# Two graph layers over one 8192 x 8192 matrix: another order of the blocks, and ScalarE's copies in batches

## The edit

The blocks after phase 1 stand in one list. Rows of phase 2 come one after another (rows 2 to 7 no longer in pairs), with blocks of phase 3 between them; the ends of two rows or columns lie four blocks or more apart. The accumulators and the rows that they wait for follow the new order. The 16 moves come in four batches of four, three units apart, and the scaling and normalization in two halves, two and three units apart; offsets behind them change accordingly.

```diff
+BY_ROW_ENDS = [(2, 0, 4), (2, 1, 4), (2, 0, 5), (2, 1, 5), (2, 0, 6), (2, 0, 7)]
+BY_ROW_ENDS += [(2, 2, 2), (2, 1, 6), (2, 2, 3), (2, 1, 7)] + [(2, 2, J) for J in range(4, 8)]
+BY_ROW_ENDS += [(3, 0, 0)] + [(2, 3, J) for J in range(3, 8)]
+BY_ROW_ENDS += [(3, 1, 0), (3, 0, 1)] + [(2, 4, J) for J in range(4, 8)]
+BY_ROW_ENDS += [(3, 1, 1), (3, 0, 2), (3, 1, 2)] + [(2, 5, J) for J in range(5, 8)]
+BY_ROW_ENDS += [(3, 0, 3), (3, 1, 3), (2, 6, 6), (3, 0, 4), (3, 1, 4), (2, 6, 7)]
+BY_ROW_ENDS += [(3, 2, 0), (3, 2, 1), (3, 2, 2), (3, 0, 5), (3, 1, 5), (2, 7, 7)]
+BY_ROW_ENDS += [(3, 2, J) for J in range(3, 6)] + [(3, 0, 6), (3, 1, 6), (3, 2, 6)]
+BY_ROW_ENDS += [(3, 3, 0), (3, 3, 1), (3, 3, 2), (3, 0, 7)] + [(3, 3, J) for J in range(3, 7)] + [(3, 1, 7)]
+BY_ROW_ENDS += [(3, 4, J) for J in range(4)] + [(3, 2, 7)]
+BY_ROW_ENDS += [(3, 4, 4), (3, 4, 5), (3, 4, 6), (3, 5, 0), (3, 3, 7)]
+BY_ROW_ENDS += [(3, 5, J) for J in range(1, 5)] + [(3, 4, 7), (3, 5, 5), (3, 5, 6)]
+BY_ROW_ENDS += [(3, 6, J) for J in range(3)] + [(3, 5, 7)] + [(3, 6, J) for J in range(3, 8)]
+BY_ROW_ENDS += [(3, 7, J) for J in range(8)]
...
-    groups += [(2, (r,), k, False) for k in range(NC - 4, NC - 1) for r in (0, 1)]
-    groups += [(2, (0,), NC - 1, False), (2, (1,), NC - 1, False)]
-    for I in range(2, NC, 2):
-        groups.append((2, (I,), I, False))
-        groups += [(2, (r,), J, False) for J in range(I + 1, NC - 1) for r in (I, I + 1)]
-        groups += [(2, (I,), NC - 1, False), (2, (I + 1,), NC - 1, False)]
-        if I == NC - 4:
-            groups += [(3, (0,), J, False) for J in range(I)]
-    groups += [(3, (1,), J, False) for J in range(NC - 4)]
-    groups += [(3, (c,), J, False) for J in range(NC - 4, NC - 1) for c in (0, 1)]
-    groups += [(3, (0,), NC - 1, False), (3, (1,), NC - 1, False)]
-    return groups + [(3, (c,), J, False) for c in range(2, NC) for J in range(NC)]
+    return groups + [(phase, (I,), J, False) for phase, I, J in BY_ROW_ENDS]
...
-        KEEP, SIDE_SQUARE, SIDE_MOVE, FOLD = 12, 14, 17, 35
+        KEEP, SIDE_SQUARE, SIDE_MOVE, FOLD = 12, 14, 17, 29
...
-        SCALE_MSG, ADD = 28, {2: 14, 3: 31}
+        SCALE_MSG, ADD = 22, {2: 14, 3: 26}
...
-        ROUND, LOWER = NORM[2] + 3, NORM[2] + 4
-        STORE = NORM[3] + 13
+        ROUND, LOWER = NORM[2] + 5, NORM[2] + 6
+        STORE = NORM[3] + 16
...
-        LAST_HALVES = ends[1, NC - 1] + 38
+        LAST_HALVES = ends[1, NC - 1] + 32
...
-                    r = due(1, n, SIDE_MOVE + k)
+                    r = due(1, n, SIDE_MOVE + k // SQUARES * 3)
...
-                    r = due(3, n, MOVE + k)
+                    r = due(3, n, MOVE + k // SQUARES * 3)
...
-                    scale_msg(r)
+                    scale_msg(r, range(HALF))
+                r = due(3, n, SCALE_MSG + 2)
+                if r is not None:
+                    scale_msg(r, range(HALF, UNITS)).then_inc(msg_scaled, 1)
...
-                    r = due(kind, n, after + 1)
+                    r = due(kind, n, after + 3)
```

More of the change, by code:

```diff
@@ L216, in by_tile @@
             return acc[q][:, :, :].rearrange("p h (t f) -> p (h t) f", f=P)
-        ACC = {2: (0, 1, 2, 3, 0, 1, 3, 0), 3: (2, 1, 3, 0, 2, 1, 3, 0)}
-        SUMMED_FOR = {(2, 4): 1, (2, 5): 2, (2, 6): 4, (2, 7): 5, (3, 0): 3, (3, 1): 6, (3, 2): 7, (3, 3): 8}
+        ACC = {2: (0, 1, 2, 3, 2, 3, 2, 2), 3: (0, 1, 3, 2, 0, 1, 3, 2)}
+        SUMMED_FOR = {(2, 4): 3, (2, 5): 4, (2, 6): 5, (2, 7): 7, (3, 0): 1, (3, 1): 2, (3, 2): 6, (3, 3): 8}
         def main_of(phase, I):
@@ L458, in move, with scale_msg @@
                                       by_square(source)[a * SQUARE:(a + 1) * SQUARE, :, b, :], ACT.Copy)
-            def scale_msg(c):
+            def scale_msg(c, tiles):
                 act.wait_ge(deg_step, 6)
                 act.wait_ge(moved, c + 1)
-                for t in range(UNITS):
+                for t in tiles:
                     mine = msgs[c % 2][:, t * P:(t + 1) * P]
@@ L466, in scale_msg @@
                     done = act.activation(mine, mine, ACT.Copy, scale=inv_deg[:, at:at + 1])
-                done.then_inc(msg_scaled, 1)
+                return done
             def norm_rows(e, tiles):
```

## What the kernel has to compute

```python
def _L0(x, d_list, adj, weight, filt, bias):      # N = 8192, 128 features
    scale = jnp.sum(d_list * filt * d_list, axis=0)
    return adj @ (scale[:, None] * (adj @ (x @ weight))) + bias
def _L1(X, H):
    msg = jnp.matmul(H.T, X)
    inv_deg = 1.0 / H.sum(axis=0)
    inv_deg = jnp.where(jnp.isinf(inv_deg), 0.0, inv_deg)
    return msg * inv_deg[:, None]
x = _layernorm(x + _L0(x, d_list, adj, weight, filt, bias))
x = _layernorm(x + _L1(x, adj))
```

## Baseline

| what | value |
|---|---|
| time, median of 3 (lowest to highest) | 2139.78 us (2139.68 to 2139.94) |
| the profiled execution: its time, its span | 2140.21 us, 2138.4 us |
| TensorE busy (matmul) | 2118.2 us, 99% |
| VectorE busy | 1737.1 us, 81% |
| ScalarE busy | 1655.0 us, 77% |
| GpSimd busy | 100.1 us, 5% |
| loaded and stored | 698.79 MB, 327 GB/s |

### One profiled run, no edit

The page is one execution under the profiler, slowest core; times in us unless marked ns, Lnnn a source line. Parts: engine busy times, 40 slices in busy tenths (PEclk is TensorE's granted clock), DMA queues, the critical chain, the costliest instruction groups (busy, mean ns, idle before and its releaser), DMA issues.

```text
span 2138.4 us, 26115 instructions
## 1 busy us (share of the span) xinstructions
PE 2118.2 (99%) x9416; PEld 1751.4 (82%) x9416; DVE 1737.1 (81%) x1797; ACT 1655.0 (77%) x2428; POOL 100.1 (5%) x24
## 2 busy tenths in 40 slices
PE   8999999999999999999999999999999999999998
PEld 6888888888888888888888888888887888888886
DVE  7988786877675765876759899999988988988987
ACT  7887787776574754865658787887879898898996
POOL 0000000000000000000000101011001020210202
PEclk9999999999999999999999999999999999999999
DMA  9999787887776776788779999999999999999996
GB/s 385 410 409 374 253 310 251 280 294 236 265 254 210 237 223 193 256 280 274 270 240 386 375 384 372 386 374 372 387 385 358 395 393 398 386 393 397 386 396 245
DMA packets 199537, 698.79 MB, mean 327 GB/s; under 512 B 20720, under 2 KB 38512, under 8 KB 192368
## 3 DMA queue, kind: packets, MB, share of 16 engines
q1 hardware_dynamic: 198832, 696.86, 89.7%
q10 hardware_dynamic: 576, 0.26, 0.0%
HBM read 692.85 MB, written 4.19 MB: 326 GB/s over the span
## 4 chain that ended last, share of the span: by engine, by line
PE 97%; DVE 1%; ACT 1%; DMA 0%; issue 0%; SPq 0%; POOLq 0%; POOL 0%; ACTq 0%; DVEq 0%
PE acc L804 96%; DVE raw_r L695 1%; PE acc L765 1%; DMA raw<-AT 0%; PE acc L774 0%; ACT hi L492 0%; DVE stats L605 0%; PE acc L861 0%; DVE below L600 0%; ACT w_hi L466 0%; ACT w_hi L457 0%; PE acc L864 0%; ACT hi L489 0%; DVE below L635 0%; POOLq L160 0%
## 5 line engine op out<-in xcount | busy, mean ns | idle before, releaser
L695 DVE TENSOR_TENSOR raw_r<-raw,hi 128x1024 fp32r<-128x1024 f32 x1312 | 1544.3, 1220 | 203.1 <-ACT hi L492 126.1
L492 ACT ACTIVATE hi<-raw 128x1024 fp32r<-128x1024 f32 x800 | 826.3, 1057 | 170.1 <-DMA raw<-A 74.7
L489 ACT ACTIVATE hi<-raw 128x1024 fp32r<-128x1024 f32 x512 | 536.6, 1051 | 54.4 <-DMA raw<-AT 34.5
L804 PE MATMUL acc<-raw_r,feats_r 128*128 128x512 f32 x1704 | 525.6, 390 | 1.6 <-DVE raw_r L695 1.6
L804 PE MATMUL acc<-hi,feats_r 128*128 128x512 f32 x1704 | 525.7, 390 | 0.9 <-ACT hi L492 0.9
L804 PE MATMUL acc<-hi,y_r 128*128 128x512 f32 x1704 | 524.8, 389 | 0.0
L804 PE MATMUL acc<-hi,w_hi_r 128*128 128x512 f32 x1360 | 393.3, 390 | 8.4 <-ACT hi L489 8.4
L804 PE MATMUL acc<-raw_r,w_hi_r 128*128 128x512 f32 x1360 | 392.5, 390 | 0.5 <-DVE raw_r L695 0.3
L804 PE MATMUL acc<-hi,w_lo_r 128*128 128x512 f32 x1360 | 392.1, 390 | 0.0
L804 PEld LDWEIGHTS acc<-raw_r,feats_r 128*128 128x128 f32 x1704 | 319.0, 188 | 71.0 <-DVE raw_r L695 5.5
L804 PEld LDWEIGHTS acc<-hi,y_r 128*128 128x128 f32 x1704 | 319.9, 188 | 66.6
(11 more groups left out here) (72 smaller groups left out, 349.3 us busy)
## 6 DMA issues: line engine op xcount, KB each, us to landing
raw<-AT SPq DMA_DIRECT2D x690, 512.0 KB, 5.0
raw<-A SPq DMA_DIRECT2D x512, 512.0 KB, 5.6
raw<-AT SPq DMA_DIRECT2D x55, 1024.0 KB, 10.9
feats<-x SPq DMA_DIRECT2D x16, 256.0 KB, 11.1
out<-below SPq DMA_DIRECT2D x7, 512.0 KB, 6.6
below<-x SPq DMA_DIRECT2D x1, 512.0 KB, 7.0
out<-below SPq DMA_DIRECT2D x2, 256.0 KB, 2.3
below<-d ACTq DMA_DIRECT2D x1, 96.0 KB, 4.4
```

The lines of the kernel that those rows point to most:

```text
L489: act.activation(slot(hi, n, HI_RING), slot(raw, n, RAW_RING), ACT.Copy, accum_out=deg_parts[:, unit.row, at:at + 1]).then_inc(hi_ready, 1)
L492: act.activation(slot(hi, n, HI_RING), slot(raw, n, RAW_RING), ACT.Copy).then_inc(hi_ready, 1)
L695: dve.tensor_tensor(slot(lo, n, RAW_RING), slot(raw, n, RAW_RING), slot(hi, n, HI_RING).bitcast(F32), ALU.subtract).then_inc(lo_ready, 1)
L804: done = pe.matmul(acc[into][:, h, :], w, tile[:, h * BANK:(h + 1) * BANK], start=start, stop=False, skip_group_check=True)
```

## Measured

The edit hardly moved the run time (+0.18%).

| what | before | after |
|---|---|---|
| time, median of 20 | 2139.76 us | 2143.55 us (2142.72 to 2144.86) |
| ratio, 95% interval | | 1.0018 (1.0011 to 1.0025) |
| the profiled execution: time, span | 2140.21 us, 2138.4 us | 2143.08 us, 2141.3 us |
| TensorE, VectorE, ScalarE busy | 2118.2, 1737.1, 1655.0 us | 2121.2, 1731.7, 1642.1 us |

What follows compares the result with a forecast made beforehand. TensorE was taken to bound the kernel where the change acts. From 2139.8 us, 4.9 us of stall saved and 1 us of new stalls added gave 2135.9 us, range 2133.8 to 2141.0 us.

Steps and rivals of the forecast that it cites:

- The stall of 4.9 us at the common end of columns 0 and 1: Phase 3, 1620 to 1680 us: TensorE falls 22 matmuls short, 4.9 us; pulling the two ends five blocks apart should remove it.
- ScalarE has 11 us free in 40 units and a column wants 12.4 us: Phase 3: 0.28 us left per unit beside the large copy; moves, scalings and normalizations leave ScalarE just about full for some 250 us.
- 1 us of new stalls: Phase 3 column ends five or six blocks apart: ScalarE's lead should carry most of the extra load; 1 us allowed as cost.
- The normalization of one column falls on the moves of the next: Phase 3, ScalarE: with column ends closer together, one column's normalization meets the next one's moves; covered by the 1 us allowed.
- The other side: Phase 3: deficits of 1 to 3 us add up over five columns, TensorE waits some 7 us, 2142 us; no chance of its own.
- Four moves back to back take somewhat less: ScalarE in phase 3: a column's 12.4 us, with moves at 0.41 us each, shrinks somewhat where four run back to back.

## Looking back

### Why the prediction was wrong

**The main cause.** In the changed kernel five columns of phase 3 end 40 units after the column before them, and TensorE then loses 35 matmuls, 7.8 us in all, more than the 4.9 us saved. ScalarE runs some units ahead of TensorE; that is its lead. At such an end it has to normalize the old column (3.3 us) among the moves of the new one, and it idles for VectorE's turned squares, 2.1 to 2.6 us at the three ends that cost most. With its moves and scalings that takes 8.8 us of its lead behind column 2 (the time up to the end of the scaling, less 1.361 us of TensorE for each unit copied in it), and it has some 6.6 us: that is the lead lost less TensorE's stall in three kernels (6.6, 6.8, 6.6 us), and 6.5 us lost made no stall in a fourth. VectorE hands the delay on: it waits for the late copies, and its own addition and statistics of the new column, 2.8 us, then come between the subtractions that TensorE needs (read from the chain of waits; no run moved them by themselves). Taking away either of ScalarE's two losses makes the kernel faster than the one before, 2139.76 us, where the changed kernel takes 2143.55 us: with the moves and all behind them three units later, so that ScalarE does not idle, it took 2136.11 us; with the normalization 24 units later and most of the idle time still there, 2137.17 us, with 9 of the 35 matmuls still missing.

Point by point:

- *The stall of 4.9 us at the common end of columns 0 and 1 goes.* Right. The two stretches that had 116 and 130 matmuls have 134 and 134, and with the new stalls removed (the moves three units later) the span fell from 2138.4 to 2134.2 us.
- *ScalarE has 11 us free in 40 units and a column wants 12.4 us; its lead carries most of this, and 1 us of new stalls is allowed for.* This is the step that failed: the term of 1 us was 7.8 us. (By its own terms a column wants 12.3 us, and a unit of 1.361 us leaves 12.2 us in 40 units; neither slip matters here.) The sum held busy time alone. What it left out is the wait for the squares, 9.5 us over six ends, which the kernel before does not have. It also took the question for one of the average, and there ScalarE had room: between 1700 and 2120 us it waited 24.6 us for loads. The lead is used up within 29 us behind one end.
- *The normalization of one column falls on the moves of the next.* Right, and it is one of the two parts of the cause: with the normalization 24 units later the missing matmuls fell from 35 to 9.
- *The other side: a deficit of 1 to 3 us a column adds up over five columns until the lead runs out, 2142 us.* The size was near, the form was not. Nothing adds up: ahead of each end ScalarE waits for loads again, its lead restored, and each end pays for itself, some 2 us at three of them. Column 5, which ends 48 units after the one before, pays nothing.
- *Four moves back to back take somewhat less.* No: four take 1.70 us, four times 0.42 us. The batches help in another way: three large copies in a row take 2.96 us, where one between two single moves starts the next move only 1.09 us after its own start. By themselves, in the old order, the batches changed nothing (2139.63 us).

What stays open: why VectorE comes late to the squares. It sits out 1.53 us for GpSimd shortly before, in the kernel before as well; with the shift that waits four units later, the wait was the same and the kernel took 2143.14 us. No run took that wait away, so its share is argued from the order of the lines, not shown.

### What to carry to other kernels

Work that an engine puts between its main instructions is paid out of its lead over the bound engine, so count it over the stretch from one row end to the next pieces of work, idle time included, not over the average of a phase. When row ends move closer together, list for each offset what of the old row now falls on the same units as the new one, on every engine in the chain: here VectorE's shift at 40 units and a column of 40 units met exactly (what that costs by itself is not shown). An engine that runs ahead can run into one that does not: three units more between VectorE's squares and ScalarE's moves, with all behind the moves as much later, were worth 7 us.

### What the runs showed of the hardware

GpSimd's power function did not end beside an unbroken stream of VectorE's subtractions. It takes 1.0 us on 128x4 at the tail, behind the last of them, and 11.6 us on 128x8 at each of the seven column ends between 1700 and 2120 us; VectorE then stands idle for 1.53 us before it gets the result, although its wait comes nine units, some 12 us, after the start. With the shift four units later GpSimd took up to 16.2 us, and VectorE idled 1.53 us all the same. Both operations on `rstd`, after (duration in ns: least, median, most), and the first in the kernel with the later shift:

```profile
L403 POOL TENSOR_TENSOR rstd<-var,minus_half x15: 5958/11636/11642, 1190.1 to 2087.1; 128x8 f32<-128x8 f32 x15
...
L407 POOL TENSOR_TENSOR rstd<-var,minus_half x2: 1008/1008/1009, 2133.5 to 2136.4; 128x4 f32<-128x4 f32 x2
```

```profile
L404 POOL TENSOR_TENSOR rstd<-var,minus_half x15: 4757/11638/16177, 1191.0 to 2087.7; 128x8 f32<-128x8 f32 x15
```

So a later wait did not help: the work seems to get done in the idle time itself. A short pause was enough where there was one. In phase 2 of the changed kernel (two lines of its timeline below) it ended after 5.96 us, at 1483.36 us, and VectorE did not have to wait for it: at 1483.04 us the subtractions had begun to stand 39 to 57 ns apart, where before, as at the column ends, each began some 80 ns before the last had ended. In the kernel before it took 2.57 us five times, where small instructions of VectorE stood between the subtractions.

```profile
1477.23 10.88 DVE L704 TENSOR_TENSOR raw_r<-raw,hi 128x1024 fp32r<-128x1024 f32 x9
1477.40 5.96 POOL L403 TENSOR_TENSOR rstd<-var,minus_half 128x8 f32<-128x8 f32 x1 [59.11 <-DVE var L633]
```

The Trainium skill, page SBUF — State Buffer, section Who interferes with whom, says that a VectorE instruction with two SBUF inputs contends with a GpSimd instruction that reads SBUF, since its second input comes through the interface that both share. The traces agree: VectorE's subtraction of `hi` from `raw` is of that kind, and in the crowded part of phase 3 GpSimd's time follows the moment at which VectorE stops (11.6 us, or 16.2 us with the later shift).

Small copies of ScalarE on 32 partitions do not overlap: four of 416 ns take 1.70 us. Three large ones of 1055 ns take 2.96 us, 0.1 us less for each pair.
